# Attention block with quantised feed-forward: a second query tile of each head is turned by VectorE and DRAM, with a new order of the units

## The chip, the cores and the metric

One core of a Trainium2 chip runs the kernel. The metric is the device time of one execution in microseconds. The engines are TensorE (PE: matmuls and transposes; PEld is its weight load), VectorE (DVE), ScalarE (ACT), GpSimd (POOL) and SyncE (SP, which here only issues DMAs). Each engine works through its own list of instructions in the written order, and semaphores join the lists.

## What is computed

```python
xn = layernorm(x)                                  # x: 1024 tokens x 256, f32
q, k, v = split(xn @ qkv_w + qkv_b)                # 16 heads of 128
scores = q @ k.T + alibi                           # causal, slope 2**(-head/2); no 1/sqrt(d)
ctx = softmax(scores) @ v
attn = ctx @ out_w + out_b
gate, up = xn @ lut[gate_idx].T, xn @ lut[up_idx].T    # 688 wide, 16-entry table
ffn = (silu(gate) * up) @ lut[down_idx].T
return x + attn + ffn
```

## The kernel before

**Numbers.** Each f32 operand of a matmul is split into a high and a low half (`hi`, `lo`) of type fp32r; `three` (L446) makes a product of three matmuls. ACT writes the high half, and DVE (for weights POOL) subtracts it to get the low half. So everything that TensorE produces is read twice, by ACT and then by DVE, before TensorE can use it again.

**Heads and steps.** Two heads make a pair; pair 0 is FIRST, pairs 1 to 6 are STEADY (a loop), pair 7 is LAST; p is 0 or 1 within the pair. A head has eight steps i = 0 to 7, one per tile of 128 query rows; only keys up to the tile are computed, so tile i has i+1 blocks of 128x128. At step i each engine does its part of tile i: PE `scores` (L539), DVE `mask` (L904: adds the bias, takes the row maximum, writes `work`), ACT `exp` (L715) with row sums, DVE `invert` (L937), POOL `norm` (L1083: divides the row; it is issued at step i+1). Three steps later (LAG) the tile is turned, since the product with v needs the keys on the partitions.

**Turning.** PE `turn` (L559) transposes each 128x128 block into the PSUM tile `ps_t`, up to four blocks a group; ACT `p_hi_of` (L722) and DVE `p_lo_of` (L943) copy the group out as `p_t`, high and low. `ps_t` has two rooms, so a group waits until the low half of the group two before it is written. Tiles 5, 6 and 7 of a head are turned at steps 0, 1 and 2 of the next head. Tile 4 (PLACED) goes another way: at step 6 DVE `turn_blocks` (L951) transposes it in blocks of 32x32 into `blocks`; SP `move` (L404) writes these to DRAM with four DMAs, waits for them and reads the whole back as `raw`; at step 2 of the next head ACT `place_hi` (L738) and DVE `place_lo` (L959) split it into `p_t`.

**Units.** The other work of TensorE is cut into units, which UNITS (L105) puts behind the steps: `q1`, `k1`, `nq0`, `nk0` (half of a head's q or k; n: of the next head), `v0` to `v3`, `pv0` and `_pv1` (context for the first or second 512 queries; `_pv1` is that of the head before, and `_pv1-` its first part), `_out0` to `_out3` (output projection of the pair before). A unit fills one of two PSUM banks `ps_u`; unit number m waits (`free_bank`, L455) until DVE has read unit m-2. `_pv1` also waits for all low halves of the head before, `place_lo` included.

**POOL and DVE for the feed-forward.** The table look-up is spread over the heads: DVE `look_up` (L934) makes a quarter of one table entry's term in `term`, POOL adds it to `w_ffn` (L1111, the sum). Term steps are TERM_AT and its like, sum steps SUM_AT. One buffer `term`: a look-up waits for the sum before it, and the sum for its look-up.

**Weights.** SP refills `qk_raw`, `v_raw`, `o_raw` when both halves of the previous load are written (`refill`, L415); the rounding stands at steps QK_W_AT, V_W_AT, O_W_AT. After the last head, TAIL (L125) orders the feed-forward, the last turns and the last context.

## Time and profile before

| what | us |
|---|---|
| median of three timed runs | 517.4 (517.08 to 519.28) |
| the profiled execution | 519.0 |
| its span, first to last instruction | 517.2 |
| PE busy | 506.4 (98%) |
| DVE busy | 414.9 (80%) |
| POOL busy | 340.6 (66%) |
| ACT busy | 320.1 (62%) |

Busy is the time in which an engine has an instruction under way. Matmuls overlap, so the durations of single matmuls add up to more than the time that they take; what one costs is the distance between its start and the next start. "Granted clock" is 1.00 where TensorE runs at 2.4 GHz and 0.50 at 1.2 GHz.

### The profile page before, as it was taken

Reading aid. Unit: us, or ns where it says so; the run is one execution under the profiler, and the core shown is the slowest. Engines: PE = TensorE matmul, PEld = TensorE weight load, DVE = VectorE, ACT = ScalarE, POOL = GpSimd, SP = SyncE. Lnnn points to the kernel's source line nnn. Section 1 sums busy time; section 2 is a strip of 40 time slices with the busy share of each in tenths; the row PEclk is TensorE's granted clock in tenths of the full one; section 3 lists DMA queues with packets and bytes.
Section 4 is the critical chain, followed back from the end, with each engine's and each line's share of the span. In section 5 each row is a group of like instructions: output and inputs, shape, how many; then the busy total and the mean of one; then the engine's idle time right before and its main releaser. Section 6 shows DMA issues by size and latency. Waiting matters only on the chain. (4 is left out here: it accounts for less than half of the span.)

```text
span 517.2 us, 10365 instructions
## 1 busy us (share of the span) xinstructions
PE 506.4 (98%) x3142; PEld 455.1 (88%) x3142; DVE 414.9 (80%) x1044; ACT 320.1 (62%) x656; POOL 340.6 (66%) x372
## 2 busy tenths in 40 slices
PE   7998999999999999999999999999999998999997
PEld 6786989989899889988998989988998897998897
DVE  6698797889788988989798978898898978764451
ACT  4786665767575756576675756585657656664430
POOL 3446776688767965787578876796678567962300
PEclk9998999999999999999999999999999999999999
DMA  7942030203011110203020302021011101010001
GB/s 267 133 87 67 0 94 1 73 21 91 0 54 37 46 46 4 69 19 91 0 71 20 91 0 67 24 48 43 28 43 27 46 14 38 3 52 1 0 22 61
DMA packets 19846, 24.56 MB, mean 47 GB/s; under 512 B 2288, under 2 KB 13552, under 8 KB 19696
## 3 DMA queue, kind: packets, MB, share of 16 engines
q1 hardware_dynamic: 18784, 23.24, 14.7%
q0 software_dynamic: 1040, 1.05, 2.4%
q8 instruction: 11, 0.18, 0.1%
q14 instruction: 11, 0.09, 0.1%
HBM read 17.99 MB, written 6.29 MB: 47 GB/s over the span
## 5 line engine op out<-in xcount | busy, mean ns | idle before, releaser
L1111 POOL TENSOR_TENSOR w_ffn<-w_ffn,term 128x1088 f32<-128x1088 f32 x60 | 152.7, 2545 | 73.7 <-DVE term L934 73.7
L719 ACT ACTIVATE work<-work,neg_max 128x128 f32<-128x128 f32 (+7 forms) x128 | 98.8, 772 | 34.6 <-DVE neg_max L919 34.6
L919 DVE CUSTOM_DVE_ANT_0 work<-ps_s,alibi 128x128 f32<-128x128 f32 (+7 forms) x128 | 96.0, 751 | 5.4 <-issue 4.9
L947 DVE TENSOR_TENSOR p_t_lo<-ps_t,p_t_hi 128x512 fp32r<-128x512 f32 (+3 forms) x160 | 85.5, 559 | 15.6 <-ACT p_t_hi L726 15.5
L1089 POOL TENSOR_SCALAR work<-work,inv_sum 128x128 f32<-128x128 f32 (+7 forms) x128 | 95.8, 748 | 0.0
L726 ACT ACTIVATE p_t_hi<-ps_t 128x512 fp32r<-128x512 f32 (+3 forms) x160 | 74.1, 496 | 26.2 <-PE ps_t L570 26.1
L570 PE MATMUL ps_t<-ident,work 128*128 128x128 f32 x496 | 73.6, 275 | 1.7 <-DVE p_t_lo L947 1.6
L448 PE MATMUL ps_u<-p_t_hi,v_hi 128*128 128x512 f32 x192 | 66.5, 346 | 2.3 <-DVE p_t_lo L962 1.9
L702 ACT ACTIVATE qk_hi<-ps_u,bias_now 128x512 fp32r<-128x512 f32 x64 | 44.2, 691 | 37.9 <-PE ps_u L450 37.8
L448 PE MATMUL ps_s<-qk_hi 128*128 128x128 f32 (+2 forms) x192 | 67.2, 350 | 0.5 <-DVE qk_lo L895 0.5
L450 PE MATMUL ps_u<-p_t_hi,v_lo 128*128 128x512 f32 x192 | 66.9, 349 | 0.0
L449 PE MATMUL ps_u<-p_t_lo,v_hi 128*128 128x512 f32 x192 | 66.6, 347 | 0.0
L449 PE MATMUL ps_s<-qk_lo,qk_hi 128*128 128x128 f32 (+2 forms) x192 | 65.8, 343 | 0.0
L450 PE MATMUL ps_s<-qk_hi,qk_lo 128*128 128x128 f32 (+2 forms) x192 | 65.5, 341 | 0.0
L570 PEld LDWEIGHTS ps_t<-ident,work 128*128 128x128 f32 x496 | 57.4, 140 | 8.8 <-POOL work L1089 3.5
L934 DVE TENSOR_SCALAR term<-codes,entry,table 128x1088 f32<-128x1088 uint8 x60 | 61.2, 1020 | 0.5 <-POOL w_ffn L1111 0.5
L1088 POOL TENSOR_TENSOR pad<-entry 128x1 f32<-128x1 f32 x128 | 42.0, 328 | 21.5 <-DVE inv_sum L941 20.8
L895 DVE SCALAR_TENSOR_TENSOR qk_lo<-ps_u,bias_now,qk_hi 128x512 fp32r<-128x512 f32 x64 | 47.3, 740 | 10.1 <-ACT qk_hi L702 10.0
L448 PE MATMUL ps_u<-xn_t_hi,qk_w_hi 128*128 128x512 f32 x128 | 54.3, 424 | 0.7 <-DVE xn_t_lo L879 0.6
L450 PE MATMUL ps_u<-xn_t_hi,qk_w_lo 128*128 128x512 f32 x128 | 50.4, 394 | 0.0
L449 PE MATMUL ps_u<-xn_t_lo,qk_w_hi 128*128 128x512 f32 x128 | 50.1, 392 | 0.0
L702 ACT ACTIVATE ctx_t_hi<-ps_u,bias_now 128x512 fp32r<-128x512 f32 x32 | 22.0, 688 | 38.5 <-PE ps_u L450 38.5
(123 smaller groups left out, 1187.3 us busy)
## 6 DMA issues: line engine op xcount, KB each, us to landing
scratch<-blocks SPq DMA_DIRECT2D x64, 80.0 KB, 2.3
raw<-scratch SPq DMA_DIRECT2D x16, 320.0 KB, 2.9
qk_raw<-w_qk SPq DMA_DIRECT2D x16, 256.0 KB, 2.8
w_ffn<-idx SPq DMA_DIRECT2D x1, 2176.0 KB, 10.7
v_raw<-w_v SPq DMA_DIRECT2D x8, 256.0 KB, 2.7
o_raw<-w_o SPq DMA_DIRECT2D x8, 256.0 KB, 3.0
acc<-b_out POOLq DMA_DIRECT2D x1, 1024.0 KB, 18.1
out<-acc SPq DMA_DIRECT2D x8, 128.0 KB, 1.7
```

The costliest lines, as they stand in the source:

```text
L448: pe.matmul(out, lhs[0], rhs[0], start=first, stop=False)
L449: pe.matmul(out, lhs[0], rhs[1], start=False, stop=False)
L450: return pe.matmul(out, lhs[1], rhs[0], start=False, stop=last)
L570: last = pe.transpose(ps_t[:, room, b * P:(b + 1) * P], slot(i)[:, j * P:(j + 1) * P], ident[:, :])
L702: act.activation(unit_place(0, p, name), ps_u[:, bank, :], ACT.Identity, bias=b).then_inc(unit_hi, 1)
L719: act.activation(slot(i), slot(i), ACT.Exp, bias=neg_max[:, col:col + 1], scale=-1.0, accum_out=row_sum[:, col:col + 1]).then_inc(exp_done, 1)
L726: act.activation(p_rows(0, i, g), ps_t[:, room, 0:len(turned(i, g)) * P].rearrange("p (j q) -> p j q", q=P), ACT.Copy).then_inc(p_hi, 1)
L919: dve.tensor_tensor_reduce(slot(i).rearrange("p (b c) -> p b c", b=banks), made_of, alibi[:, p, S - width:S].rearrange("p (b c) -> p b c", ...
L934: dve.tensor_scalar(target, codes[:, piece], column(entry, n, p), column(table, n, p), ALU.is_equal, ALU.mult).then_inc(term_ready, 1)
L947: dve.tensor_tensor(p_rows(1, i, g), ps_t[:, room, 0:len(turned(i, g)) * P].rearrange("p (j q) -> p j q", q=P), p_rows(0, i, g).bitcast(F3 ...
L1089: pool.tensor_scalar(slot(i % NT), slot(i % NT), inv_sum[:, col:col + 1], 1.0, ALU.mult, ALU.mult).then_inc(normed, 1)
L1111: pool.tensor_tensor(piece, piece, term[:, :], ALU.add).then_inc(term_added, 1)
```

## The change

Tile 5 joins tile 4: PLACED becomes (4, 5). PE's turn of tile 5 (six transposes a head), its two groups in `p_t_hi` and `p_t_lo` and its entry in TAIL go; GROUPS of a head fall from 10 to 8. In their place come a second `turn_blocks` at step 6, a second set of four writes and one read in `move`, a `place_hi` (tile 4 at step 1, tile 5 at step 2) and a `place_lo` (both at step 2, tile 5 behind tile 4). In `move` the eight writes of the two tiles go first and the two reads after them. `raw` and `blocks` grow from 640 to 1408 columns.

`move(n, 0)` goes ahead of the refill of `qk_raw`, and `move(n, 1)` ahead of the second one. QK_W_AT goes from 6 to 4, but in the first head to 7; O_W_AT from 5 to 3; SUM_AT from 1, 2, 4, 7 to 0, 2, 6, 7. The look-ups move to steps 0, 2, 3, 7, except in the first head (3, 4, 6, 7) and the second, where they stay at 1, 2, 4, 7. The units get other steps in all six lists.

```diff
...
 LN_STEPS = 6
 WARM_UP = 36, 14
-QK_W_AT = 6
+QK_W_AT = 4
+QK_W_FIRST_AT = 7
 V_W_AT = 2
-O_W_AT = 5
+O_W_AT = 3
 ALIBI_AT = 3
-SUM_AT = 1, 2, 4, 7
+SUM_AT = 0, 2, 6, 7
 FFN_LO_AT = {3: 0, 4: 1, 6: 2, 7: 3}
 LAG = 3
-BLOCKS_AT = 6
-PLACED_HI_AT = 2
-PLACED_LO_AT = 2
+BLOCKS_AT = 6, 6
+PLACED_HI_AT = 1, 2
+PLACED_LO_AT = 2, 2
 B32 = 32
 BANDS = P // B32
-PLACED = 4
-BAND = (PLACED + 1) * B32
-GROUPS = [-(-(i + 1) // 4) if i != PLACED else 0 for i in range(NT)]
+PLACED = 4, 5
+BLOCK_COLS = sum(i + 1 for i in PLACED) * P
+GROUPS = [-(-(i + 1) // 4) if i not in PLACED else 0 for i in range(NT)]
 GROUPS_BEFORE = [sum(GROUPS[:i]) for i in range(NT + 1)]
 HEAD_GROUPS = GROUPS_BEFORE[NT]
...
 FIRST, STEADY, LAST = "first", "steady", "last"
 UNITS = {
     FIRST: [
-        (("q1", -1), ("k1", 1), ("nq0", 2), ("v0", 3), ("v1", 4), ("nk0", 5), ("pv0", 7), ("v2", 7)),
-        (("v3", 0), ("q1", 1), ("k1", 2), ("_pv1-", 3), ("_pv1", 4), ("nk0", 5), ("nq0", 6),
+        (("q1", -1), ("k1", 0), ("nk0", 4), ("v0", 4), ("v1", 6), ("nq0", 6), ("v2", 7), ("pv0", 7)),
+        (("k1", 0), ("v3", 1), ("q1", 2), ("nq0", 3), ("_pv1-", 3), ("_pv1", 4), ("nk0", 5),
          ("pv0", 7)),
     ],
     STEADY: [
-        (("q1", 0), ("k1", 0), ("_out0", 1), ("_out1", 2), ("nq0", 3), ("_pv1-", 4), ("_pv1", 4),
-         ("nk0", 5), ("v0", 5), ("v1", 6), ("v2", 6), ("pv0", 7)),
-        (("k1", 0), ("q1", 0), ("_out2", 1), ("v3", 2), ("_out3", 2), ("_pv1-", 4), ("_pv1", 4),
+        (("q1", 0), ("_out0", 0), ("_out1", 0), ("k1", 1), ("nq0", 2), ("nk0", 3), ("_pv1-", 4),
+         ("_pv1", 4), ("v0", 5), ("v1", 6), ("v2", 6), ("pv0", 7)),
+        (("k1", 0), ("_out2", 0), ("q1", 1), ("v3", 2), ("_out3", 3), ("_pv1-", 4), ("_pv1", 4),
          ("nq0", 5), ("nk0", 6), ("pv0", 7)),
     ],
     LAST: [
-        (("k1", 0), ("_out0", 1), ("q1", 1), ("_out1", 2), ("nq0", 2), ("_pv1-", 4), ("_pv1", 4),
-         ("nk0", 5), ("v0", 5), ("v1", 6), ("v2", 7), ("pv0", 7)),
-        (("k1", 0), ("q1", 2), ("_out2", 3), ("v3", 4), ("_out3", 4), ("_pv1-", 5), ("_pv1", 6),
+        (("k1", 0), ("q1", 0), ("_out0", 0), ("_out1", 1), ("nk0", 2), ("nq0", 3), ("_pv1-", 4),
+         ("_pv1", 4), ("v0", 6), ("v1", 6), ("v2", 7), ("pv0", 7)),
+        (("_out2", 0), ("v3", 1), ("k1", 1), ("_out3", 2), ("q1", 3), ("_pv1-", 3), ("_pv1", 5),
          ("pv0", 7)),
     ],
 }
-TAIL = (("turn", 5), ("placed", PLACED), ("gate_up", 0), ("out", 0), ("out", 1), ("turn", 6), ("gate_up", 1), ("turn", 7),
-        ("gate_up", 2), ("pv", 1), ("gate_up", 3), ("out", 2), ("gate_up", 4), ("gate_up", 5),
+TAIL = (("placed", 4), ("gate_up", 0), ("out", 0), ("out", 1), ("turn", 6), ("gate_up", 1), ("turn", 7),
+        ("placed", 5), ("gate_up", 2), ("pv", 1), ("gate_up", 3), ("out", 2), ("gate_up", 4), ("gate_up", 5),
         ("out", 3), ("gate_up", 6), ("gate_up", 7), ("gate_up", 8), ("gate_up", 9), ("gate_up", 10),
         ("gate_up", 11))
-TERM_FIRST_AT = 2, 3, 6, 7
+TERM_FIRST_AT = 3, 4, 6, 7
 TERM_SECOND_AT = 1, 2, 4, 7
-TERM_AT = 1, 2, 4, 7
-TERM_LATE_AT = 0, 3, 4, 7
+TERM_AT = 0, 2, 3, 7
+TERM_LATE_AT = 0, 2, 3, 7
 def term_at(kind, p, i):
...
             def move(n, p):
-                sp.wait_ge(blocks_turned, head_no(n, p) + 1)
-                for a in range(BANDS):
-                    sp.dma_start(scratch[:, :, a, :].rearrange("b p x -> p b x"),
-                                 blocks[a * B32:(a + 1) * B32, :, :, :].rearrange("p b j c -> p b (j c)")
-                                 ).then_inc(blocks_out, 16)
-
-                sp.wait_ge(blocks_out, n * (32 * BANDS) + (p + 1) * (16 * BANDS))
-                sp.dma_start(raw[:, :], scratch[:, :, :, :].rearrange("b p a x -> (b p) (a x)")).then_inc(blocks_back, 16)
+                for t, i in enumerate(PLACED):
+                    sp.wait_ge(blocks_turned, n * (2 * len(PLACED)) + p * len(PLACED) + t + 1)
+                    for a in range(BANDS):
+                        sp.dma_start(scratch[t][:, :, a, :].rearrange("b p x -> p b x"),
+                                     blocks_of(i)[a * B32:(a + 1) * B32, :, :, :].rearrange("p b j c -> p b (j c)")
+                                     ).then_inc(blocks_out[t], 16)
+                for t, i in enumerate(PLACED):
+                    sp.wait_ge(blocks_out[t], n * (32 * BANDS) + (p + 1) * (16 * BANDS))
+                    sp.dma_start(raw[:, part_of(i)],
+                                 scratch[t][:, :, :, :].rearrange("b p a x -> (b p) (a x)")).then_inc(blocks_back[t], 16)
             def refill(n, to_the_end):
+                move(n, 0)
                 sp.wait_ge(qk_w_hi, n * 2 + 3)
                 sp.wait_ge(qk_w_lo, n * 2 + 3)
                 sp.dma_start(qk_raw[:, :, :], w_qk[n * 2 + 3]).then_inc(qk_landed, 16)
-                move(n, 0)
                 if not to_the_end:
                     sp.wait_ge(v_w_hi, n + 2)
                     sp.wait_ge(v_w_lo, n + 2)
                     sp.dma_start(v_raw[:, :, :], w_v[n + 2]).then_inc(v_landed, 16)
+                move(n, 1)
+                if not to_the_end:
                     sp.wait_ge(qk_w_hi, n * 2 + 4)
                     sp.wait_ge(qk_w_lo, n * 2 + 4)
                     sp.dma_start(qk_raw[:, :, :], w_qk[n * 2 + 4]).then_inc(qk_landed, 16)
-                move(n, 1)
                 sp.wait_ge(o_w_hi, n + 1)
                 sp.wait_ge(o_w_lo, n + 1)
                 sp.dma_start(o_raw[:, :, :], w_o[n + 1]).then_inc(o_landed, 16)
...
                     pe.wait_ge(p_lo, groups_to(n, p, 3 if c == 0 else -1))
                     if c == 1:
-                        pe.wait_ge(placed_lo, head_no(n, p))
+                        pe.wait_ge(placed_lo, head_no(n, p) * len(PLACED))
                     if p == 0 and c == 0:
                         pe.wait_ge(unit_used, number(n, kind, 0, "v1"))
                     if p == 1 and c == 1:
...
             def turn(n, p, i, back):
-                if i == PLACED:
+                if i in PLACED:
                     return
                 pe.wait_ge(normed, tile_no(n, p, i - NT if back else i) + 1)
                 for g in range(GROUPS[i]):
...
                 act.activation(alibi[:, parity, :], alibi[:, 0 if second else parity, :], ACT.Copy,
                                scale=2.0 ** -0.5 if second else 0.5).then_inc(alibi_ready, 1)
-            def place_hi(n, p):
-
-                act.wait_ge(blocks_back, n * 32 + p * 16 + 16)
-                act.activation(placed_rows(0), placed_raw(), ACT.Copy).then_inc(placed_hi, 1)
+            def place_hi(n, p, t):
+
+                i = PLACED[t]
+                act.wait_ge(blocks_back[t], n * 32 + p * 16 + 16)
+                act.activation(placed_rows(0, i), placed_raw(i), ACT.Copy).then_inc(placed_hi, 1)
             def pair(n, kind):
                 for p in range(2):
...
                         t = lagged(kind, p, i)
                         if t is not None:
                             p_hi_of(n, p, t, i < LAG)
-                        if i == PLACED_HI_AT and not (kind == FIRST and p == 0):
-                            place_hi(n, p - 1)
+                        for t in range(len(PLACED)):
+                            if i == PLACED_HI_AT[t] and not (kind == FIRST and p == 0):
+                                place_hi(n, p - 1, t)
                         for name, step in units_of(kind, p):
                             if step == i and is_split(name):
                                 hi_of(n, p, name, bank_of(kind, p, name), number(n, kind, p, name))
...
                                            ACT.Copy).then_inc(codes_ready, 1)
                         if i == ALIBI_AT and not (kind == LAST and p == 1):
                             make_alibi(n, p + 1, 1 - p)
-                        if i == QK_W_AT and kind != LAST:
+                        if i == (QK_W_FIRST_AT if kind == FIRST and p == 0 else QK_W_AT) and kind != LAST:
                             act.wait_ge(qk_landed, n * 32 + (p + 3) * 16)
                             act.wait_ge(unit_done, last_of(n, kind, p, "q1", "k1"))
                             act.activation(qk_w[0][:, p, :, :], qk_raw[:, :, :], ACT.Copy).then_inc(qk_w_hi, 1)
...
                 if what == "turn":
                     p_hi_of(PAIRS, 0, no, True)
                 elif what == "placed":
-                    place_hi(PAIRS - 1, 1)
+                    place_hi(PAIRS - 1, 1, PLACED.index(no))
                 elif what == "gate_up":
                     silu_of(no)
                     if no > 0:
...
                     dve.wait_ge(made, 4)
                 elif i == 0:
                     dve.wait_ge(alibi_ready, 2 * n + p)
-                if i == 0 and not (kind == FIRST and p == 0):
-                    dve.wait_ge(blocks_turned, head_no(n, p))
+                if i < len(PLACED) and not (kind == FIRST and p == 0):
+                    dve.wait_ge(blocks_turned, (head_no(n, p) - 1) * len(PLACED) + i + 1)
                 elif i >= 4 or not (kind == FIRST and p == 0):
                     dve.wait_ge(p_turned, groups_to(n, p, i - 4))
                 width, col = (i + 1) * P, p * NT + i
...
                                       ps_t[:, room, 0:len(turned(i, g)) * P].rearrange("p (j q) -> p j q", q=P),
                                       p_rows(0, i, g).bitcast(F32), ALU.subtract).then_inc(p_lo, 1)
-            def turn_blocks(n, p):
-
-                dve.wait_ge(normed, tile_no(n, p, PLACED) + 1)
+            def turn_blocks(n, p, t):
+
+                i = PLACED[t]
+                dve.wait_ge(normed, tile_no(n, p, i) + 1)
                 if not (isinstance(n, int) and n == 0 and p == 0):
-                    dve.wait_ge(blocks_out, n * (32 * BANDS) + p * (16 * BANDS))
-                dve.transpose(blocks[:, :, :, :].rearrange("p b j c -> p j b c"),
-                              slot(PLACED).rearrange("p (j b c) -> p j b c", b=BANDS, c=B32)).then_inc(blocks_turned, 1)
-
-            def place_lo(n, p):
-
-                dve.wait_ge(placed_hi, head_no(n, p) + 1)
-                dve.tensor_tensor(placed_rows(1), placed_raw(), placed_rows(0).bitcast(F32),
+                    dve.wait_ge(blocks_out[t], n * (32 * BANDS) + p * (16 * BANDS))
+                dve.transpose(blocks_of(i).rearrange("p b j c -> p j b c"),
+                              slot(i).rearrange("p (j b c) -> p j b c", b=BANDS, c=B32)).then_inc(blocks_turned, 1)
+
+            def place_lo(n, p, t):
+
+                i = PLACED[t]
+                dve.wait_ge(placed_hi, head_no(n, p) * len(PLACED) + t + 1)
+                dve.tensor_tensor(placed_rows(1, i), placed_raw(i), placed_rows(0, i).bitcast(F32),
                                   ALU.subtract).then_inc(placed_lo, 1)
             def add_out(c, bank, no):
...
```

## Rows read from the trace of the kernel before

**Rows 1.** The page, part 1: busy time, share of the span, instructions.
```profile
PE 506.4 (98%) x3142; PEld 455.1 (88%) x3142; DVE 414.9 (80%) x1044; ACT 320.1 (62%) x656; POOL 340.6 (66%) x372
```

**Rows 2.** Busy time by stretch (busy, instructions per engine; last granted clock, DMA), one pair.
```profile
core 0: us, PE busy (x) PEld busy (x) DVE busy (x) ACT busy (x) POOL busy (x), PEclk, DMA share, GB/s
204.87:260.56 55.69, 55.69 (x352) 50.43 (x352) 48.34 (x123) 36.52 (x76) 41.59 (x45) 1.00 0.14 42
```

**Rows 3.** Timeline of PE where head 5 begins (start, duration, instruction).
```profile
205.09 0.28 PE L450 MATMUL ps_s<-qk_hi,qk_lo 128*128 128x128 f32 x1
205.21 0.84 PE L570 MATMUL ps_t<-ident,work 128*128 128x128 f32 x6
205.81 0.48 PE L448 MATMUL ps_u<-xn_t_hi,qk_w_hi 128*128 128x512 f32 x1
206.12 0.40 PE L449 MATMUL ps_u<-xn_t_lo,qk_w_hi 128*128 128x512 f32 x1
206.36 0.40 PE L450 MATMUL ps_u<-xn_t_hi,qk_w_lo 128*128 128x512 f32 x1
```

**Rows 4.** Timeline of DVE: tile 5's low halves, and the 32x32 transpose of tile 4.
```profile
233.84 1.02 DVE L947 TENSOR_TENSOR p_t_lo<-ps_t,p_t_hi 128x512 fp32r<-128x512 f32 x2 [0.32 <-ACT p_t_hi L726]
228.49 0.83 DVE L956 STREAM_TRANSPOSE blocks<-work 128x640 f32<-128x640 f32 x1
```

**Rows 5.** Instructions of line 962 (place_lo): durations in ns, min/median/max.
```profile
L962 DVE TENSOR_TENSOR p_t_lo<-raw,p_t_hi x16: 808/1733/1741, 45.8 to 459.4; 128x640 fp32r<-128x640 f32 x16
```

**Rows 6.** Timelines of POOL and DVE around one place_lo, and another place_lo.
```profile
213.44 2.55 POOL L1111 TENSOR_TENSOR w_ffn<-w_ffn,term 128x1088 f32<-128x1088 f32 x1 [2.07 <-DVE term L934]
...
214.95 1.74 DVE L962 TENSOR_TENSOR p_t_lo<-raw,p_t_hi 128x640 fp32r<-128x640 f32 x1
...
409.52 0.81 DVE L962 TENSOR_TENSOR p_t_lo<-raw,p_t_hi 128x640 fp32r<-128x640 f32 x1
```

**Rows 7.** Timelines of DVE and PE where head 6 begins (PE 231.31).
```profile
231.10 1.36 DVE L934 TENSOR_SCALAR term<-codes,entry,table 128x1088 f32<-128x1088 uint8 x1
232.38 0.74 DVE L895 SCALAR_TENSOR_TENSOR ctx_t_lo<-ps_u,bias_now,ctx_t_hi 128x512 fp32r<-128x512 f32 x1
...
231.31 0.27 PE L448 MATMUL ps_s<-qk_hi 128*128 128x128 f32 x1
```

**Rows 8.** Timelines of DVE and PE: place_lo of head 6, and _pv1 behind it.
```profile
241.35 1.73 DVE L962 TENSOR_TENSOR p_t_lo<-raw,p_t_hi 128x640 fp32r<-128x640 f32 x1
...
243.84 0.47 PE L448 MATMUL ps_u<-p_t_hi,v_hi 128*128 128x512 f32 x1
```

**Rows 9.** The page, part 6 (DMAs: count, KB, us to landing); timeline of SP.
```profile
scratch<-blocks SPq DMA_DIRECT2D x64, 80.0 KB, 2.3
raw<-scratch SPq DMA_DIRECT2D x16, 320.0 KB, 2.9
...
232.55 1.82 SPq L408 DMA_DIRECT2D scratch<-blocks  x4
```

**Rows 10.** Second head: PE and POOL timelines; one stretch, columns as in Rows 2.
```profile
47.72 0.47 PE L448 MATMUL ps_u<-p_t_hi,v_hi 128*128 128x512 f32 x1 [1.95 <-DVE p_t_lo L962]
...
44.26 2.52 POOL L1111 TENSOR_TENSOR w_ffn<-w_ffn,term 128x1088 f32<-128x1088 f32 x1 [2.70 <-DVE term L934]
...
50.00:51.00 1.00, 1.00 (x4) 0.71 (x4) 0.69 (x4) 0.54 (x1) 1.00 (x1) 0.50 0.44 152
```

**Rows 11.** First head: timeline of ACT, end of the weights' rounding and k1.
```profile
18.70 0.62 ACT L713 ACTIVATE v_w_hi<-v_raw 128x512 fp32r<-128x512 f32 x1
...
20.73 0.67 ACT L702 ACTIVATE qk_hi<-ps_u,bias_now 128x512 fp32r<-128x512 f32 x1
```

**Rows 12.** What PE waited for: us in total, times, longest us.
```profile
PE ps_t L570 <- DVE p_t_lo L947: 1.6, 3, 0.6
...
PE ps_s L448 <- DVE qk_lo L895: 0.5, 1, 0.5
```

**Rows 13.** Timelines of DVE and PE after the last head: tile 7's low halves, last context.
```profile
466.25 1.28 DVE L947 TENSOR_TENSOR p_t_lo<-ps_t,p_t_hi 128x512 fp32r<-128x512 f32 x2
...
467.86 0.39 PE L448 MATMUL ps_u<-p_t_hi,v_hi 128*128 128x512 f32 x1
```

More of the change, by code:

```diff
@@ L195, in block_ffn @@
         work = sb("work", [P, sum(SLOT_W)])
-        raw = sb("raw", [P, BANDS * BAND])
-        blocks = sb("blocks", [P, BANDS, PLACED + 1, B32])
+        raw = sb("raw", [P, BLOCK_COLS])
+        blocks = sb("blocks", [P, BLOCK_COLS])
         xn_t = [sb(f"xn_t_{s}", [P, KT, S], F32R) for s in ("hi", "lo")]
@@ L249, in block_ffn @@
         unit_used, term_ready = sem("unit_used"), sem("term_ready")
-        blocks_turned, blocks_out = sem("blocks_turned"), sem("blocks_out")
-        blocks_back = sem("blocks_back")
+        blocks_turned = sem("blocks_turned")
+        blocks_out, blocks_back = [[sem(f"blocks_{i}_{where}") for i in PLACED] for where in ("out", "back")]
         placed_hi, placed_lo = sem("placed_hi"), sem("placed_lo")
@@ L285, in p_rows, with part_of, placed_raw, placed_rows @@
             return rows[:, :, PT_BACK - P:]
-        def placed_raw():
-            return raw[:, :].rearrange("p (a j c) -> p j a c", a=BANDS, c=B32)
-        def placed_rows(part):
-            rows = p_t[part][:, 0:(PLACED + 1) * PT_ROW].rearrange("p (j q) -> p j q", q=PT_ROW)
-            return rows[:, :, 0:P].rearrange("p j (a c) -> p j a c", c=B32)
+        def part_of(i):
+            at = 0 if i == PLACED[0] else (PLACED[0] + 1) * P
+            return slice(at, at + (i + 1) * P)
+        def placed_raw(i):
+            return raw[:, part_of(i)].rearrange("p (a j c) -> p j a c", a=BANDS, c=B32)
+        def placed_rows(part, i):
+            rows, q = p_t[part][:, 0:(i + 1) * PT_ROW].rearrange("p (j q) -> p j q", q=PT_ROW), (i - 4) * P
+            return rows[:, :, q:q + P].rearrange("p j (a c) -> p j a c", c=B32)
+        def blocks_of(i):
+            return blocks[:, part_of(i)].rearrange("p (b j c) -> p b j c", b=BANDS, c=B32)
         def head_no(n, p):
@@ L640, in _ @@
                     pe.wait_ge(p_lo, HEADS * HEAD_GROUPS)
-                    pe.wait_ge(placed_lo, HEADS)
+                    pe.wait_ge(placed_lo, HEADS * len(PLACED))
                     units += 1
@@ L981, in pair @@
                             p_lo_of(n, p, t, i < LAG)
-                        if i == PLACED_LO_AT and not (kind == FIRST and p == 0):
-                            place_lo(n, p - 1)
-                        if i == BLOCKS_AT:
-                            turn_blocks(n, p)
+                        for t in range(len(PLACED)):
+                            if i == PLACED_LO_AT[t] and not (kind == FIRST and p == 0):
+                                place_lo(n, p - 1, t)
+                        for t in range(len(PLACED)):
+                            if i == BLOCKS_AT[t]:
+                                turn_blocks(n, p, t)
                         if i == NT - 1:
@@ L1031, in _ @@
                 elif what == "placed":
-                    place_lo(PAIRS - 1, 1)
+                    place_lo(PAIRS - 1, 1, PLACED.index(no))
                 elif what == "gate_up":
@@ L1096, in pair @@
                             norm(n, p, i - 1)
-                        if i == QK_W_AT and kind != LAST:
+                        if i == (QK_W_FIRST_AT if kind == FIRST and p == 0 else QK_W_AT) and kind != LAST:
                             qk_lo(2 * n + p + 3, p)
```

2 lines of the change are left out of this document (1 added, 1 removed).

## Prediction

> **What bounds the kernel now.** I read the busy times first, then the stretches of one pair of heads, then PE's timeline, and only then the waits. PE is busy 98% of the span, DVE 80% [rows 1]. One steady pair (heads 5 and 6) takes 55.69 us; PE is busy for all of it, DVE for 48.34, POOL for 41.59 [rows 2]. The reader should next see that PE is not only busy but gapless: in the timeline a 512-column matmul starts 0.24 us after the one before, 128-column ones 0.11 to 0.12 us [rows 3], and the starts follow at that pace through the whole pair. So in the steady part each matmul removed shortens the kernel, as long as DVE, ACT and POOL deliver in time. DVE has 7.35 us of slack per pair, which the added work will draw on. PE waits for other engines only in the first pair and the last [rows 10, 12].
>
> By the Trainium skill, Perfetto Trace Analysis, section Identifying the Most-Contended Engine, matmul busy time is a bad measure of closeness to the roof and weight-load busy time is a better one. That is 88% here [rows 1]; by it PE would have some 12% in hand, and taking six transposes away could leave the time as it is. The starts [rows 3] show no room, so I give that reading the small chance of the fourth rival.
>
> **The change, part by part.**
>
> *Transposes removed.* Tile 5's six transposes start at 205.21 and the next matmul at 205.81: 0.60 us. That matmul then keeps 0.31 us instead of some 0.23, so a head gives 0.68 us [rows 3]. Sixteen heads (fifteen at step 0, one in the tail): 16 x 0.68 = **-10.9 us**, all on PE.
>
> *DVE.* Removed per head: two low halves, 1.02 us [rows 4]. Added: a 32x32 transpose of 768 columns, 0.83 x 768/640 = 1.00 [rows 4], and a second place_lo. The 16 known ones take 0.81 to 1.74 us for 640 columns [rows 5], so 768 columns cost 0.97 to 2.09. Net +0.95 to +2.07 a head, 1.9 to 4.1 a pair: DVE gets to 50.2 to 52.5 us of a pair of 55.69 - 1.36 = 54.33. It fits, but with 2 to 4 us of slack instead of 7.35, so gates must be walked one by one. Which end of the range holds? The long place_lo began at 214.95, while POOL's sum ran from 213.44 to 215.99, and ended 0.70 us after it, about its short length; another took 0.81 [rows 6]. The long form is therefore mostly a wait for POOL. After the change the sum of part 1 follows the look-up at the end of DVE's step 2, behind both place_lo, and that of part 0 should be over by then. I take the short 0.97, and it even shortens tile 4's place_lo towards 0.81.
>
> By the Trainium skill, SBUF: State Buffer, section Who interferes with whom, the port pair of DVE and GpSimd is an exclusive lock. By that, a place_lo that starts first would hold up POOL instead and cost 0.97 whatever follows; one that starts second would pay up to a whole sum, the far end of the third rival.
>
> *The gate at _pv1.* Before, place_lo ended at 241.35 + 1.73 = 243.08 and PE started _pv1 at 243.84 [rows 8]: 0.76 us to spare. Two short place_lo (0.81 + 0.97 = 1.78) take as long as the old one, and PE has the same work in between (about 4.9 us from the end of tile 7's turn). The gate stays open: 0.
>
> *The gate at the head's start.* In an even head _out0 now follows q1 directly, and it needs the last context of the odd head read by DVE. Before, that ended at 232.38 + 0.74 = 233.12, 1.81 us after the head's first matmul at 231.31 [rows 7]. Tile 5's transpose puts 1.00 in front of it; the look-up in between (1.36 us, while POOL rounded q/k weights, now done at step 4) can fall to 0.83: ready 1.81 to 2.8 after the start, likely 2.28. PE arrives after three 0.11 us scores and a projection of 6 x 0.23: 1.72. Wait 0.1 to 1.1 us; with the ScalarE weight rounding that also leaves step 5 I take 0.4. Six STEADY even heads: **+2.4** (0.6 to 6.6). In odd heads DVE idles at step 6 waiting for v2, which covers the transpose: 0; without that cover, 0.5 each.
>
> *DMA and SP.* Per head now eight writes, two reads. Four writes take SP 1.82 us to issue, land in 2.3, a read lands in 2.9 [rows 9]. Tile 4 is back after about 2 x 1.82 + 0.34 + 2.9 = 6.9 us (before: 7, since the read then waited for the writes to land), tile 5 after 3.64 + 2.3 + 0.34 + 2.9 = 9.2. They are turned 2.4 to 3.9 us before the head ends and placed 5 to 10 us into the next: 1 to 3 us in hand, cost 0. Behind SP's moves now stand the refills of q/k weights; they go out early in the next head and are wanted at its step 4, over 8 us later: 0. Without that cover ACT stands at the rounding, and exp behind it.
>
> *POOL and ACT.* POOL's list is reordered: q/k and output weights earlier, no sum at step 4, so that tile 5 is divided before its transpose at step 6 (0.19 + 0.81 to 1.1 us, hidden by p_lo of tile 3 and tile 4's transpose). ACT swaps two copies for one: 0.
>
> *First pair.* Here gates move. In the first head k1 alone is left at steps 0 to 3, and DVE must write k1's low half before mask 1. ACT rounds weights until 19.3 [rows 11], then k1, so scores of tile 3 start about 1.2 us later than PE could; shorter old waits disappear: **+0.4** (-0.5 to +1.5). In the second head POOL has its sum of part 0 at step 0, but the look-up that it needs stays at DVE's step 1. norm of tile 0 stands behind that sum in POOL's list, and PE's turn of tile 0 waits for norm. Look-up done about 7.6 us into the head, sum 2.52 [rows 10], norm and a lock 0.5 to 2: turn 0 at 10.7 to 12, while PE is there at 8.3. So about +3.2, and k1 waits some 0.5 for v2's low half. That replaces the old wait for place_lo, 1.95 us by the row and 2.1 by the starts, after which the granted clock fell to 0.50 [rows 10]: 1.2 GHz for some 3.5 us by the matmuls' starts, so half of that, 1.75 us, lost. I leave that loss in. Net **+1.3** (-4 to +3).
>
> *Last pair.* Before, turns waited 1.6 us in three places for low halves of the groups before them, tile 5's among them, and scores 0.5 for q1 [rows 12]; with the gaps around them 2.7 us by the starts. Without tile 5 the first kind goes; the earlier _pv1- of the last head leaves about 0.7: **-2.0** (-2.7 to -0.5).
>
> *Tail.* Tile 7's low halves ended at 467.53, and PE began the last context at 467.86 [rows 13]. Tile 5's place_lo now stands in between, 0.97, and the removed turn brings PE 0.68 nearer only as a whole: **+0.6** (0 to 1.5).
>
> **Sum.** -10.9 + 2.4 + 0.4 + 1.3 - 2.0 + 0.6 = -8.2 us. Against the profiled execution's 519.0 (span 517.2 and 1.8 around it) that is 510.8; it lay 1.6 above the median of the timed runs, so the forecast for the median is 517.4 - 8.2 = 509.2, about **509**.
>
> **The rivals.**
>
> 1. *Clean.* None of the new gates closes and the old wait of the second head goes, because the blocks leave earlier: -10.9 - 2.7 - 2.1 - 1.75 = -17.5, so 500; with half of it, 504. For it: SP was waiting for weights before its first blocks. Against: the order of POOL's list in the second head.
>
> 2. *The head's start closes in every head.* DVE's chain from mask 6 to the context's low half is late by 0.5 to 0.6 us in all 14 heads: +7.7 instead of +2.4, so 514.5. For it: DVE at 92 to 97% of the pair. Against: the idle time at step 6 of odd pairs.
>
> 3. *Slower: the lock.* POOL's work falls on both place_lo, each in its long form. Then low halves of tile 5 come 2.09 - 0.76 = 1.3 us after PE wants _pv1, in 14 heads +18.6: 509.2 + 18.6 = 528. It decides from 8.2/14 = 0.6 us per head on. Against: the sums' new steps.
>
> 4. *Unchanged.* Transposes were free, or the blocks' two trips come late and ACT waits about 0.6 us a head for tile 5: 517. For it: nine DMAs stand ahead of the second read, where four stood before. Against: the gapless starts [rows 3] and the 1 to 3 us in hand.
>
> **How the numbers follow.** Chances: forecast 0.62, clean 0.13, head's start 0.15, lock 0.05, unchanged 0.05. A measurement of this kernel tells 0.5% (2.6 us) from no change, so the lines are 514.8 and 520.0. Faster: 0.62 + 0.13 + most of 0.15 = 0.87; same: 0.08; slower: 0.05. The range takes the forecast with its bounds and half of the two neighbours: 503 to 514.
>
> **What would show it.** In the trace of the changed kernel: 400 transposes at the turn's line instead of 496; a steady pair of 54.4 to 55 us with PE's only wait at _out0, for the context's low half; place_lo of 768 columns near 0.97 us; PE waiting about 3 us at the turn of tile 0 in the second head, for POOL's norm, and half the clock after it; no waits of turns for low halves in the last pair. PE waiting for place_lo at _pv1 in every head, or ACT waiting for the read of raw, would make the prediction wrong.

## Result and profile after

The changed kernel runs in **517.0 us** (median of 20 runs, 515.77 to 520.72) against 518.9 for the kernel before (20 runs beside them): a ratio of 0.9971, 95% interval 0.9959 to 0.9984. So it is 0.3% faster, less than the 0.5% that the prediction took as the line to no change, where 1.6% was forecast; 509 and the range of 503 to 514 were missed. Its first profiled execution has a span of 517.2 us.

Page of the changed kernel, part 1 (answers to [rows 1]):
```profile
PE 496.4 (96%) x3046; PEld 442.9 (86%) x3046; DVE 415.8 (80%) x1044; ACT 319.3 (62%) x640; POOL 341.9 (66%) x372
```
PE's busy time fell by 10.0 us (506.4 before), about the 10.9 of the forecast, but the median time by only 1.9: PE now waits. The turn's line has 400 transposes, as foreseen.

Busy times of one odd and one even head of the changed kernel (columns as in [rows 2], which they answer to):
```profile
207.97:234.30 26.33, 25.85 (x159) 23.04 (x159) 22.97 (x58) 18.20 (x37) 21.63 (x23) 1.00 0.22 64
234.30:263.23 28.93, 28.77 (x184) 26.00 (x183) 24.99 (x66) 18.14 (x37) 20.05 (x23) 1.00 0.28 78
```
A pair takes 55.26 us instead of 55.69. The even head gave 0.32 us, the odd one (26.44 before) only 0.11: there PE idles for 0.48 us. Where, its timeline shows (columns: start, us, engine, line, operation; in brackets the wait); the first row is an odd head, the next one an even head, then the second head and the third:
```profile
214.90 0.30 PE L583 MATMUL ps_t<-ident,work 128*128 128x128 f32 x1 [0.48 <-DVE p_t_lo L962]
...
236.40 0.39 PE L461 MATMUL ps_u<-o_w_hi,ctx_t_hi 128*128 128x256 f32 x1 [0.16 <-DVE ctx_t_lo L910]
...
51.59 0.33 PE L583 MATMUL ps_t<-ident,work 128*128 128x128 f32 x1 [3.03 <-POOL work L1108]
...
70.67 0.38 PE L461 MATMUL ps_u<-o_w_hi,ctx_t_hi 128*128 128x256 f32 x1 [1.56 <-DVE ctx_t_lo L910]
```
The bracket is shorter than the gap, since the matmul before counts as busy beyond its pace; by the starts the four are 0.64, 0.33, 3.20 and 1.73 us. The first stands in each of six odd steady heads, the second in five even ones. The last pair has four more gaps of 0.58 to 0.81 us.

What changed place, segment by segment, by the start of each head's first scores (us; after minus before). The second column is the first profiled execution, the third that of the same kernel run again later (517.6 us; see the eleventh run):

| segment | forecast | first profile | run again |
|---|---|---|---|
| up to the first scores | 0 | +2.97 | +0.04 |
| first head | +0.4 | +0.93 | +0.93 |
| second head | +0.6 | -0.89 | +0.71 |
| six even steady heads | -1.7 | -0.67 | -0.71 |
| six odd steady heads | -4.1 | -0.80 | -0.87 |
| last pair and tail | -3.4 | -1.54 | -1.60 |
| sum | -8.2 | 0.0 | -1.5 |

The late start belongs to one execution, in which VectorE waited a second time, for 2.0 us, for an input tile. Without it 6.7 us of the forecast are missing, and the largest part, 3.2, lies in the odd heads.

### The profile page after: what moved, and what is told of

Its sections match the earlier page's. It is cut to its first block and busy times, and to the rows that moved or that the text cites. A ratio compares the mean times of both kernels' runs of the same rounds, so it can differ in the third digit from the quotient of the medians.

```text
span 517.2 us, 10193 instructions
## 1 busy us (share of the span) xinstructions
PE 496.4 (96%) x3046; PEld 442.9 (86%) x3046; DVE 415.8 (80%) x1044; ACT 319.3 (62%) x640; POOL 341.9 (66%) x372
## 5 line engine op out<-in xcount | busy, mean ns | idle before, releaser
L1108 POOL TENSOR_SCALAR work<-work,inv_sum 128x128 f32<-128x128 f32 (+7 forms) x128 | 104.3, 815 | 0.0
L739 ACT ACTIVATE p_t_hi<-ps_t 128x512 fp32r<-128x512 f32 (+3 forms) x128 | 60.3, 497 | 37.8 <-PE ps_t L583 37.0
L949 DVE TENSOR_SCALAR term<-codes,entry,table 128x1088 f32<-128x1088 uint8 x60 | 59.6, 994 | 17.6 <-POOL w_ffn L1130 17.4
L962 DVE TENSOR_TENSOR p_t_lo<-ps_t,p_t_hi 128x512 fp32r<-128x512 f32 (+3 forms) x128 | 69.0, 559 | 1.4 <-ACT p_t_hi L739 1.2
L583 PE MATMUL ps_t<-ident,work 128*128 128x128 f32 x400 | 59.6, 273 | 6.6 <-DVE p_t_lo L962 3.5
L1107 POOL TENSOR_TENSOR pad<-entry 128x1 f32<-128x1 f32 x128 | 33.8, 264 | 42.7 <-DVE inv_sum L956 42.7
L583 PEld LDWEIGHTS ps_t<-ident,work 128*128 128x128 f32 x400 | 47.8, 140 | 12.4 <-issue 5.7
## 6 DMA issues: line engine op xcount, KB each, us to landing
w_ffn<-idx SPq DMA_DIRECT2D x1, 2176.0 KB, 10.9
```

The source lines that it names most:

```text
L583: last = pe.transpose(ps_t[:, room, b * P:(b + 1) * P], slot(i)[:, j * P:(j + 1) * P], ident[:, :])
L739: act.activation(p_rows(0, i, g), ps_t[:, room, 0:len(turned(i, g)) * P].rearrange("p (j q) -> p j q", q=P), ACT.Copy).then_inc(p_hi, 1)
L949: dve.tensor_scalar(target, codes[:, piece], column(entry, n, p), column(table, n, p), ALU.is_equal, ALU.mult).then_inc(term_ready, 1)
L962: dve.tensor_tensor(p_rows(1, i, g), ps_t[:, room, 0:len(turned(i, g)) * P].rearrange("p (j q) -> p j q", q=P), p_rows(0, i, g).bitcast(F3 ...
L1108: pool.tensor_scalar(slot(i % NT), slot(i % NT), inv_sum[:, col:col + 1], 1.0, ALU.mult, ALU.mult).then_inc(normed, 1)
```

## Experiments

All are edits of the changed kernel; ratios are to the kernel before, measured beside them.

**First: the second head.**
```diff
-TERM_SECOND_AT = 1, 2, 4, 7
+TERM_SECOND_AT = 0, 2, 4, 7
```


> One change to the changed kernel: in the second head the first table look-up stands at DVE's step 0 instead of step 1, so that POOL's sum at its step 0 has its operand in time. Theory A (the order of POOL's list makes the 3.2 us wait at the turn of tile 0): that wait falls below 1 us, nothing later takes it up, and the time goes from 517.0 to about 514.3. Rival (any cause late in the head sets the end: place_lo or the lock between DVE and POOL takes its place, as the 1.95 us of the kernel before did): the wait stays at 2 us or more, or the next heads give it back, and the time stays within 0.7 us of 517.


Measured: 513.99 us, 0.9911 (0.9894 to 0.9927). The second head fell to 25.07 us (26.99 and 28.59 in the two executions above), its 3.2 us gap was replaced by two of about 0.65, and nothing later took the rest up. Theory A holds: a sum set to POOL's step 0 whose look-up stays at DVE's step 1 held the division of tile 0.

**Second: cover for the odd heads.**
```diff
 STEADY, odd:
-("q1", 1), ("v3", 2)
+("q1", 1), ("v3", 1)
```


> One change to the changed kernel: in the odd heads of the steady pairs the value projection v3 goes from step 2 to step 1, so that PE has 1.5 us more work between the turns of tiles 6 and 7. Theory B (PE's 0.64 us gap at tile 7's turn is a missing 0.6 us of cover, since DVE's low half of tile 6 comes late behind a 1.55 us look-up): the gap goes in six heads, a steady pair falls from 55.25 to 54.6 and the time to 513.2. Rival (DVE, busy for 50 to 52 us of a pair, is itself the bound): the gap reappears at another gate of the same pair, the pair stays above 55.1 and the time above 516.


Measured: 517.81 us, 0.9976 (0.9963 to 0.9989). The gap left tile 7's turn and came back at tile 0's, as the rival said:
```profile
216.15 0.30 PE L583 MATMUL ps_t<-ident,work 128*128 128x128 f32 x1 [0.56 <-POOL work L1108]
```
The profile names POOL, yet DVE decides. Tile 7's low halves began at 215.33, 0.82 us earlier, and 0.81 us is also what lay between tile 6's low halves (214.09) and tile 7's turn (214.90) above: the wait for a free room of `ps_t`. v3's low half now stood ahead of it on DVE.

**Third: the start of the even heads.**
```diff
 STEADY, even:
-("q1", 0), ("_out0", 0), ("_out1", 0), ("k1", 1)
+("q1", 0), ("k1", 0), ("_out0", 0), ("_out1", 1)
```


> One change to the changed kernel: in the even heads of the steady pairs k1 goes in front of _out0 (step 0), and _out1 to step 1, so that _out0 starts 1.4 us later in the head. Theory C (the start gate is short of cover by 0.3 us in five heads and 1.7 us in the third head): those waits go, a steady pair falls from 55.25 to 54.9, and the time by 3.4 to 513.6. Rival (the chain of DVE behind it is late as a whole): DVE comes late to the next gate, the turn of tile 7, the pair stays at 55.2 and the time within 0.8 us of 517.


Measured: 518.1 us, 0.999 (0.9975 to 1.0004): no gain. The wait moved to k1, almost unchanged in the third head (1.67 us by the starts, 1.73 before), since k1 takes the PSUM bank that the context still holds. Not where the unit stands, but when the context's low half is written, sets this gate.

**Fourth: the three together.**
```diff
+TERM_SECOND_AT = 0, 2, 4, 7
+odd:  ("v3", 1)
+even: ("q1", 0), ("k1", 0), ("_out0", 0), ("_out1", 1)
```


> The three edits together. If the three gaps are independent shortages of cover, the gains add up: 2.7 + 3.8 + 3.4 = 9.9, so 507.1, and a steady pair of 54.3. If DVE is the bound, closing one gate opens the next: the pair stays above 55.0 and the time above 514.


Measured: 515.39 us, 0.9936 (0.9921 to 0.9951), slower than the first edit alone. Odd and even heads each grew by 0.1 us; the gains don't add up.

**Fifth: the tile without the order.** Tile 5 moved, with the UNITS, look-up, sum and rounding steps of the kernel before.
```diff
-QK_W_AT = 4
+QK_W_AT = 6
-O_W_AT = 3
+O_W_AT = 5
-SUM_AT = 0, 2, 6, 7
+SUM_AT = 1, 2, 4, 7
...
```


> One part alone: tile 5 goes the way over DVE and DRAM and the blocks leave ahead of the refills, but units, look-ups, sums and weight roundings keep the steps of the kernel before. If the 96 transposes are worth their 10.9 us and the old order can carry DVE's added 1 to 2 us a head, the time is 507 to 509 (517.4 less 10.9 and about 2 for old waits, plus 0.5 to 2). If the old order cannot, PE waits once a head or more for DVE, 0.5 us or more each, and the time is 514 or above; then the new order was needed, and its own gaps are the price.


Measured: 536.61 us, 1.0355 (1.0337 to 1.0373), 17.8 above the kernel before. What was waited for in that kernel (us in total, times, longest):
```profile
DVE blocks L972 <- POOL work L1108: 10.3, 8, 1.4
...
PE ps_t L583 <- POOL work L1108: 9.4, 14, 1.1
...
PE ps_s L461 <- DVE qk_lo L910: 7.2, 8, 1.4
```
DVE stands in front of tile 5's transpose until POOL, behind weights and a sum, has divided tile 5; units, masks and scores queue behind it. This wait of 1.3 us comes once in each pair. In every steady head tile 4's place_lo also takes the long form that my third rival priced (1.74 us, 0.81 in the changed kernel), and PE waits 0.8 us at tile 1's turn for the division that POOL does behind it. So the move needs the order: POOL's roundings and sums stand elsewhere in the changed kernel, and this wait is gone.

**Sixth: the order without the tile.** PE turns tile 5 again.
```diff
-PLACED = 4, 5
+PLACED = 4,
-BLOCKS_AT = 6, 6
+BLOCKS_AT = 6,
-TAIL = (("placed", 4), ...
+TAIL = (("turn", 5), ("placed", 4), ...
...
```


> The other part alone: the changed kernel's order of work and early blocks, with tile 5 turned by PE again. If the new gaps come from the order (the sum at POOL's step 0 in the second head, the look-up in the odd heads), they stay, and the 96 transposes come on top: 517.0 + 10.9 = 527.9, at least 525. If they come from DVE's added load, they close again and the time is 519 to 522.


Measured: 522.68 us, 1.0083 (1.0065 to 1.0101), between the two expectations. Busy times of an odd head, and in it POOL's division of tile 7 and DVE's look-up of step 0:
```profile
207.42:233.74 26.32, 26.32 (x166) 23.74 (x165) 21.71 (x60) 18.13 (x38) 22.10 (x23) 1.00 0.14 41
```
```profile
211.50 1.14 POOL L1108 TENSOR_SCALAR work<-work,inv_sum 128x1024 f32<-128x1024 f32 x1
```
```profile
212.28 0.94 DVE L949 TENSOR_SCALAR term<-codes,entry,table 128x1088 f32<-128x1088 uint8 x1
```
With six more transposes it takes 26.32 us, without them 26.33: in the odd heads their removal bought nothing. Here PE is busy for the whole head. Tile 7's turn starts at the same point of the head in both, 6.96 and 6.93 us after its first scores, here without a wait. What holds that point is the division: the look-up ends 0.58 us behind its end in both kernels, whether it starts 4.86 us into the head behind tile 5's low halves (here, 0.94 long) or 4.22 us into it (changed kernel, where these low halves are gone, 1.55 long; lines at the thirteenth run). So the change frees DVE and PE ahead of this gate, and neither gains from it. In the even heads the transposes are worth 0.94 (29.86 against 28.92); the new order alone makes these heads 0.6 longer than before (29.27), with gaps at `_out0` and `_out1`.

**Seventh: the sum behind the division.** With the edits of the first and second runs:
```diff
-SUM_AT = 0, 2, 6, 7
+SUM_AT = 1, 2, 6, 7
```


> Look-up of the second head at step 0 and v3 at step 1, as in two runs before, and POOL's sum of part 0 behind the division of tile 0 (step 1 instead of 0). Theory D (POOL's list is the cause in all odd heads: the sum stands ahead of the division of tile 0): the 0.72 us gap at tile 0's turn that v3's move opened goes, the odd heads become gapless, a pair falls to 54.6 and the time to 514.0 - 6 x 0.65 = 510.1. Rival (the sum then meets place_lo and the lock hits it): low halves of the placed tiles come up to 1 us later, PE waits at _pv1 or at a turn, and the time stays above 513.


Measured: 515.01 us, 0.994 (0.992 to 0.9961). The gap at tile 0's turn stayed at 0.72 us. POOL divided tile 0 by 210.20, over 2 us before PE was there, so theory D falls; the turn again came 0.82 us after the start of tile 7's low halves.

**Eighth: the context ahead of the look-up.** With the edit of the first run, in odd heads only:
```diff
-if i == NT - 1:
+if i == NT - 1 and p == 0:
     look_up(n, kind, p, term_at(kind, p, i))
 ...
-if term_at(kind, p, i) is not None and i < NT - 1:
+if term_at(kind, p, i) is not None and (i < NT - 1 or p == 1):
     look_up(n, kind, p, term_at(kind, p, i))
```


> Look-up of the second head at step 0, and in odd heads the last look-up (0.83 to 1.68 us) behind the context's low half instead of ahead of it on DVE. Theory E (the wait at the start of the even heads is that look-up): the waits of 1.73 us in the third head and 0.33 in five others go, 0.26 in one more, and the time falls by 3.6 to 510.4; a pair by 0.33 to 54.9. Rival (ScalarE's high half or a late mask holds it): the look-up then delays mask 0 and low halves behind it, the gap moves to a turn, and the time stays above 513.


Measured: 512.77 us, 0.9887 (0.9872 to 0.9903), the fastest version that computes everything. The third head gave 1.2 us (30.30 to 29.11). In the other even heads the 0.33 us gap went, but 0.16 opened at `_out1` and the head gave only 0.03 (28.91 to 28.88): there the next link was just as late. In the last head the context's gap of 0.80 went, and the one at tile 7's turn grew from 0.81 to 1.68.

**Ninth: the odd heads' look-up.** With the first run's edit, and POOL's first sum at step 1 in every head. In odd steady heads the first look-up goes to step 1:
```diff
+TERM_ODD_AT = 1, 2, 3, 7
...
```


> Look-up of the second head at step 0, POOL's sum of part 0 behind the division of tile 0 in every head, and in the odd steady heads look-up 0 at DVE's step 1, behind the low half of tile 6, instead of step 0. Theory F (what makes the odd heads late is one DVE operation: look-up 0 starts while POOL divides tile 7 and takes 1.55 us instead of 0.83, ahead of mask 1 and the low half of tile 6): the look-up takes 0.83 to 0.9, the 0.65 us gap at tile 7's turn goes, an odd head falls from 26.3 to 25.7 and the time to 514.0 - 6 x 0.65 = 510.1. Rival (DVE's load as a whole makes the odd heads late; the look-up only moves): the gap reappears at the turn of tile 0 or at _pv1, odd heads stay above 26.1 and the time above 512.7.


Measured: 518.65 us, 1.0004 (0.9993 to 1.0014): worse by 4.7 us than the first run. Timelines of DVE, POOL and PE in an odd head:
```profile
212.94 0.84 DVE L952 TENSOR_SCALAR term<-codes,entry,table 128x1088 f32<-128x1088 uint8 x1
...
215.44 2.59 DVE L982 TENSOR_TENSOR p_t_lo<-raw,p_t_hi 128x640 fp32r<-128x640 f32 x2
```
```profile
213.94 2.54 POOL L1133 TENSOR_TENSOR w_ffn<-w_ffn,term 128x1088 f32<-128x1088 f32 x1 [2.67 <-DVE term L952]
216.44 0.78 POOL L1110 TENSOR_TENSOR pad<-entry 128x1 f32<-128x1 f32 x1
217.19 1.19 POOL L1111 TENSOR_SCALAR work<-work,inv_sum 128x256 f32<-128x256 f32 x1
```
```profile
218.43 0.33 PE L586 MATMUL ps_t<-ident,work 128*128 128x128 f32 x1 [0.67 <-POOL work L1111]
```
The look-up took 0.84 instead of 1.55, and the gap at tile 7's turn went. But the sum now met both place_lo, which took 2.59 us together instead of 1.69, and POOL's division of tile 1 stood behind them (0.78 + 1.19 instead of 0.19 + 0.48). PE waited at tile 1's turn. This is the mechanism of my third rival, but PE pays for it at tile 1's turn and not at `_pv1`.

**Tenth: several at once.** With the ninth and eighth edits:
```diff
-("k1", 0), ("nk0", 4)
+("k1", 1), ("nk0", 4)
-("q1", 3), ("_pv1-", 3)
+("q1", 3), ("_pv1-", 4)
```


> The edits of the run before, with the last look-up of odd heads behind the context's low half (worth 1.2 us in an earlier run), k1 of the first head at step 1 instead of 0 (gap of 1.2 us ahead of the scores of tile 3) and the early part of the last head's context at step 4 instead of 3 (gap of 0.67 us for the accumulation of an output projection). If the gaps are separate: 510.1 - 1.2 - 1.2 - 0.6 = 507.1, about the forecast for the changed kernel. If DVE is the bound, 510 or more, with gaps at later gates.


Measured: 522.12 us, 1.0066 (1.0046 to 1.0086). k1 a step later lengthened the first head from 19.8 to 21.96 us, and the later `_pv1-` made a 3.0 us gap in the last head out of one of 0.67. Both guesses were wrong.

**Eleventh: the changed kernel again, unedited.**


> The changed kernel once more, unedited, for the start and the spread: in its first profile the first head began at 20.4 us, in every later profile of a kernel with the same start at 17.3 to 17.7. Theory G (the late start is a late input transfer of that execution alone, and the spread of 5 us comes from the clock, which falls after the 3.2 us wait of the second head in some executions): the first head begins at 17.4 to 17.7, the timed runs lie between 515.5 and 518.5, 1.5 us apart in two heaps, and the second head takes 27.0 or 28.4. Rival (the start is later in this kernel): it begins at 20 again.


Measured: 517.62 us, 0.9991 (0.9977 to 1.0004). The first scores start at 17.44; the second head takes 28.59 us. Theory G holds on the start; the timed runs (516.0 to 518.8) lie less clearly apart than it said. Granted clock (third number from the end) in a stretch of 1 us behind the same gap, in the first execution and in this one:
```profile
52.50:53.50 1.00, 1.00 (x6) 0.82 (x5) 1.00 (x6) 0.15 (x1) 1.00 (x1) 1.00 0.00 0
```
```profile
49.60:50.60 1.00, 1.00 (x4) 0.77 (x3) 1.00 (x6) 0.00 (x0) 1.00 (x1) 0.50 0.00 0
```

**Twelfth: cover on PE alone.** With the eighth run's edits:
```diff
+PE_STEP = {(STEADY, 1, "v3"): 1, (FIRST, 1, "q1"): 1}
-if step == i:
+if PE_STEP.get((kind, p, name), step) == i:
     unit(n, kind, p, name)
```


> Look-up of the second head at step 0 and context first, as in the fastest run so far (512.8), and on PE alone v3 of the odd steady heads at step 1 instead of 2 (q1 in the second head likewise); ScalarE and DVE keep their order. Theory H (the odd heads lack cover on PE, DVE is not the bound): the 0.65 us gap at tile 7's turn goes in six heads and in the second one, tile 0's turn waits 0.05 us, a pair falls from 55.2 to 54.6, and the time to 512.8 - 7 x 0.6 = 508.6. Rival (DVE or POOL sets the pace of the odd heads): PE waits at the next gate for the same time, the pair stays at 55.1 or more and the time above 512.


Measured: 514.76 us, 0.9926 (0.9907 to 0.9946), 2.0 slower than without the edit. Tile 7's turn no longer waits, tile 0's waits for 0.60 us: DVE reached tile 7's low halves 9.05 us into the head instead of 8.51, after 0.45 us of waiting for ScalarE's high half. The second head lost 0.6 us too (25.68 against 25.08). More work for PE in front of a gate does not help where the chain behind it is late.

**Thirteenth: short sums.** With the first run's edit. It leaves out most of the feed-forward's table:
```diff
-pool.tensor_tensor(piece, piece, term[:, :], ALU.add).then_inc(term_added, 1)
+few = piece[:, 0:128]
+pool.tensor_tensor(few, few, term[:, 0:128], ALU.add).then_inc(term_added, 1)
```


> Look-up of the second head at step 0; POOL's sums add 128 of the 1088 columns of each piece, which leaves out most of the table's bias. If POOL's sums (2.5 us each, and the look-ups that collide behind them) make the odd and the third head late: look-up 0 takes 0.83, the gaps of 0.65 and 1.73 go, odd heads fall to 25.7 and the time to 514.0 - 6 x 0.65 - 1.7 = 508.4 or less. If it is DVE's own load, odd heads stay at 26.2 and the time above 512.


Measured: 507.97 us, 0.9798 (0.9772 to 0.9824). POOL and DVE around tile 7 of an odd head, in this kernel and then in the changed one:
```profile
201.76 0.46 POOL L1131 TENSOR_TENSOR w_ffn<-w_ffn,term 128x128 f32<-128x128 f32 x1
...
202.81 1.13 POOL L1108 TENSOR_SCALAR work<-work,inv_sum 128x1024 f32<-128x1024 f32 x1
```
```profile
204.57 0.84 DVE L949 TENSOR_SCALAR term<-codes,entry,table 128x1088 f32<-128x1088 uint8 x1
```
```profile
209.38 2.54 POOL L1130 TENSOR_TENSOR w_ffn<-w_ffn,term 128x1088 f32<-128x1088 f32 x1
...
212.04 1.12 POOL L1108 TENSOR_SCALAR work<-work,inv_sum 128x1024 f32<-128x1024 f32 x1
```
```profile
212.19 1.55 DVE L949 TENSOR_SCALAR term<-codes,entry,table 128x1088 f32<-128x1088 uint8 x1
```
With the short sum POOL divides tile 7 at 202.81 to 203.94, before the look-up at 204.57. With the full sum it starts at 212.04, and the look-up begins 0.15 us behind it and takes 1.55 instead of 0.84. In both kernels it begins 4.22 us into the head (starts at 200.35 and 207.97); what differs from there on is its length, by 0.71 us, and the gap at tile 7's turn was 0.64. One pair of this kernel:
```profile
200.35:226.02 25.67, 25.67 (x160) 23.09 (x159) 22.33 (x58) 18.02 (x37) 13.16 (x23) 1.00 0.25 65
226.02:254.95 28.93, 28.77 (x184) 26.00 (x183) 24.90 (x66) 18.13 (x37) 11.03 (x22) 1.00 0.28 78
```
The odd head has no idle PE left: 25.67, where the forecast had 26.44 - 0.68 = 25.76. DVE still does all that the change added to it, so that work is not what made the odd heads late. The even head keeps its gap at `_out0`. The third head went from 30.29 to 29.09, and the last pair and tail gave 0.8.

**Fourteenth: a short place_lo.** With the first run's edit, from the second head on; it leaves out 640 of tile 5's 768 columns:
```diff
-dve.tensor_tensor(placed_rows(1, i), placed_raw(i), ...)
+dve.tensor_tensor(placed_rows(1, i)[:, j], placed_raw(i)[:, j], ...)   # tile 5: j = slice(0, 1)
```


> Look-up of the second head at step 0; from the second head on DVE's low half of tile 5 covers 128 of its 768 columns, which leaves the others at old values: 0.8 us less DVE work a head. If DVE's load is the bound, the gaps at the turn of tile 7 and at the head's start shrink, and the time falls by 0.4 us or more a head to 508 or less. If the gaps come from what stands ahead of these gates, and place_lo lies behind them, nothing moves: odd heads 26.3, even heads 28.9, time 513.5 to 514.2.


Measured: 513.32 us, 0.9898 (0.9872 to 0.9923); 0.7 below the first run. Odd heads 26.3, even ones 28.9, all gaps of the steady heads as they were: there the low half that the change adds to DVE costs nothing. The 0.7 us come from the last head, whose gap of 0.67 ahead of `_pv1-` is gone: PE waits there for an addition that stands behind tile 5's place_lo on DVE.

## Why the prediction was wrong, step by step

**Transposes, -10.9: right as a price of PE, wrong as a gain of the kernel.** Where PE is gapless before and after, in the odd head of the thirteenth run, the head gives 26.44 - 25.67 = 0.77 us for the 0.68 that I took. The fourth rival's reading of the Trainium skill (Perfetto Trace Analysis, Identifying the Most-Contended Engine: weight-load busy time as the measure of closeness to the roof) would have left room in PE; in that odd head its weight loads are busy for 23.09 of 25.67 us, 90%, with PE busy throughout, so here the measurement decides against it.

**The step that failed: odd heads at 0.** I wrote that DVE's idle time at step 6 covers the added transpose, and walked the gates of the odd heads no further. I had walked the look-up at step 7, not the one that the change moves to step 0. It lands on POOL's division of tile 7, which stands behind a sum of 2.54 us; it takes 0.7 us longer, mask 1 and tile 6's low half follow it on DVE, and PE waits 0.64 us at tile 7's turn in six heads, 3.8 us together. The segment misses its forecast by 3.2 of the 6.7 us that are missing above. That the sums are the cause is shown by the thirteenth run. That nothing in front of this gate was won by the removed work is shown by the sixth, where tile 7's turn starts at the same point of the head. By the Trainium skill, SBUF — State Buffer, section Who interferes with whom, a DVE instruction of the look-up's kind can need the port pair that it shares with GpSimd, and whichever issues second stands still for the whole of the other. The trace agrees on the wait: the look-up ended at 213.74, 0.58 us behind the division (212.04 + 1.12 = 213.16), though not the 0.84 that a whole look-up takes; so too in the sixth run. I had used that rule for place_lo alone.

**The gate at `_out0`, +2.4: right in five heads, too small in the third.** Foreseen 0.4, measured 0.33 each, and 3.4 in all. In the third head it is 1.73: the last look-up waited 0.28 us for a sum and took 1.68 beside POOL's division:
```profile
68.20 1.68 DVE L949 TENSOR_SCALAR term<-codes,entry,table 128x1088 f32<-128x1088 uint8 x1 [0.28 <-POOL w_ffn L1130]
69.81 0.73 DVE L910 SCALAR_TENSOR_TENSOR ctx_t_lo<-ps_u,bias_now,ctx_t_hi 128x512 fp32r<-128x512 f32 x1
```
The eighth run took 1.2 us of it back.

**Second head, +0.6 in all: the wait right, the clock loss in most executions, not in all.** The wait at tile 0's turn is 3.20 us, as worked out, for the reason given; the first run shows it. The kept clock loss did not come in the first execution (-0.89) and came in the second (+0.71). By the mean granted clock of the timed runs (last section) it came in 24 of the 32 of this kernel.

**First head, +0.4:** the foreseen 1.2 us gap ahead of tile 3's scores is there, 1.20; of the two old waits (0.33 and 0.48) only the first went, so +0.93, inside its bounds.

**Last pair and tail, -3.4 in all: -1.5.** The old waits went, but four new ones came, 0.67, 0.58, 0.80 and 0.81 us (an addition in front of `_pv1-`, tile 3's low half, the context's, tile 6's). I had put 1.3 for new waits: 0.7 ahead of `_pv1-`, which came, and 0.6 ahead of the last context, where none came. The other three, 2.2 us, were not foreseen.

**What held at 0:** place_lo of both tiles takes 1.69 us together and in the steady heads nothing waits at `_pv1`; the blocks' reads land in 3.0 and 3.6 us (median), in time in every head. Only after the last head is tile 4's read late: ScalarE waits 2.17 us for it (until 458.90) and VectorE 3.07 us for ScalarE, where neither waited before. That is one of the signs that I named as proving me wrong. VectorE's place_lo (1.66 us there) and, three instructions on, tile 6's low half follow, for which PE waits in the last of the four gaps above; what the late read costs no run separates. POOL's reordering, also at 0, adds no wait at tile 5's transpose; what it and the rest of the order are worth once the tile has moved, the fifth run shows: 536.6 - 517.0 = 19.6 us.

**The baseline.** 517.4 was the median of three runs; 20 gave 518.9. 8.2 below that is 510.7, so 1.5 of the 8 us between forecast and result are the baseline's, the rest is the table's.

## What to carry to other kernels

When a change takes work from the busiest engine, walk each gate of each kind of head (or loop parity) through the queues of the other engines, with every operation that the change moves, not only those it adds; a moved look-up cost more here than the added work. Ask of each moved operation what stands beside it on the engine with which it excludes itself, and how long that one may have been pushed back. To find which of several late links sets a gate, shorten one (thirteenth and fourteenth runs) rather than move it: in most of the runs here a moved one opened the next gate.
